# A state-space scan with a ternary layer: a new slot plan of its early and late stages, past values across chunks, and the addition behind the scan

## The diff under test

`EARLY` and the tables move: the projections to slots 15 and 0 (from 14), the steps of softplus and of the splits by up to a slot and a half later, the second half of the ternary layer to slots 12 to 14 (from 13 to 15). The statistics of the two tiles of a half are taken in two slots instead of one. The first softplus step (`relu_plus`) waits for the exponential alone. For the unit that opens a stream in the next chunk GpSimd makes the past value directly from the end of the stream's last states, into `carry`, instead of copying the end and multiplying later; where a batch opens there is neither past value nor addition. VectorE's addition for the next unit is issued right behind the scan, ahead of the work of place 0. The saves and loads move with their stages. `unit` and `ring` number the units from a table. Taking out the unused register form of `Chunk` is cut from the diff below.

```diff
-EARLY = 2
+EARLY = 1
...
+STATS = {4: (0, 0, 0), 5: (0, 0, 1), 8: (0, 1, 0), 9: (0, 1, 1), 11: (1, 0, 0), 12: (1, 0, 1), 14: (1, 1, 0), 15: (1, 1, 1)}
...
+PLACES = [(c, s) for c in range(NCH + 1) for s in range(UPC) if at(Chunk(c), s) is not None]
+NUMBER = {p: n for n, p in enumerate(PLACES)}
+UNITS = [at(Chunk(c), s) for c, s in PLACES]
+INNER = list(accumulate([0] + [ls > 0 for c, g, ls in UNITS]))
+ADDED = list(accumulate([0] + [ls > 0 or not c.opens for c, g, ls in UNITS]))
+
+
+def unit(ch, s):
+
+    return NUMBER[ch.off + s // UPC, s % UPC]
+
+
+def ring(ch, s, n):
+
+    return unit(ch, s) % n
+
+
+def has_past(c, ls):
+
+    return ls > 0 or not c.opens
+
+
+def crossings(c, g):
+
+    return STREAMS * (c.off - c.off // CPB - 1) + g + 1
...
+                if (ng, ls) == (0, 0):
+                    sp.wait_ge(S["c_out"], c.times(16, 16))
...
+                if s == 1 and nxt.exists():
+                    c_save(nxt)
...
-                if s == 7 and nxt.exists():
                     u_save(nxt, 0)
-                if s == 8 and nxt.exists():
-                    u_load(nxt, 0)
                 if s == 8 and two.exists():
                     load_xt(two)
                 if s == 9 and nxt.exists():
                     c_load(nxt, 0, 1, unit(i, 7) + 1)
+                    u_load(nxt, 0)
                 if s == 11 and nxt.exists():
                     c_load(nxt, 0, 2, unit(i, 9) + 1)
                     u_save(nxt, 1)
                 if s == 13 and nxt.exists():
                     c_load(nxt, 0, 3, unit(i, 11) + 1)
-                if s == 14 and (i + -1).exists():
-                    store(i + -1, 0)
-                if s == 12 and nxt.exists():
                     u_load(nxt, 1)
-                if s == 15 and two.exists():
-                    c_save(two)
+                if s == 14 and prev.exists():
+                    store(prev, 0)
                 if s == 15 and nxt.exists():
                     c_load(nxt, 1, 0, unit(i, 13) + 1)
...
             def take_past(i, s):
 
-                u = at(i, s + 2)
-                if u is None:
-                    return
-                c, g, ls = u
+                c, g, ls = at(i, s)
                 h, ng = g % H, g // H
-                rest = past[:, ring(i, s + 2, 2), :]
-                if ls == 0 and c.opens:
-                    nc.gpsimd.tensor_tensor(rest, zeros[:], zeros[:], ALU.mult).then_inc(S["past_ok"], 1)
-                    return
-                if ls == 0:
-                    pool.wait_ge(S["afirst_ok"], c.times(2, 1))
-                    pool.wait_ge(S["carry_ok"], c.times(STREAMS, g + 1 - STREAMS))
-                    end = carry[:, g, :]
-                else:
-                    if ls == NLS // 2:
-                        pool.wait_ge(S["afirst_ok"], c.times(2, 2))
-                    end = states[ring(i, s, 4)][:, :, LS - 1]
-                nc.gpsimd.tensor_tensor(rest, a_first[c.par][:, h, ng * G:(ng + 1) * G, ls], end,
-                                        ALU.mult).then_inc(S["past_ok"], 1)
+                end = states[ring(i, s, 4)][:, :, LS - 1]
+                if ls < NLS - 1:
+                    pool.wait_ge(S["afirst_ok"], c.times(2, 1 + (ls + 1) // QT))
+                    nc.gpsimd.tensor_tensor(past[:, ring(i, s + 2, 2), :], a_first[c.par][:, h, ng * G:(ng + 1) * G, ls + 1], end,
+                                            ALU.mult).then_inc(S["past_ok"], 1)
+                    pool.wait_ge(S["past_ok"], INNER[unit(i, s + 2) + 1])
+                elif (c + 1).exists() and not (c + 1).opens:
+                    pool.wait_ge(S["afirst_ok"], (c + 1).times(2, 1))
+                    nc.gpsimd.tensor_tensor(carry[:, g, :], a_first[(c + 1).par][:, h, ng * G:(ng + 1) * G, 0], end,
+                                            ALU.mult).then_inc(S["carry_ok"], 1)
+                    pool.wait_ge(S["carry_ok"], crossings(c + 1, g))
...
-                if s in (3, 7):
-                    first_products(c, (s - 3) // 4)
+                if s in (4, 7):
+                    first_products(c, (s - 4) // 3)
...
                     h = states[ring(i, s, 4)]
-                    pool.wait_ge(S["scan_ok"], n + 1)
+                    pool.wait_ge(S["scan_ok"], unit(i, s) + 1)
                     take_past(i, s)
-                    if i.reg is None and i.off == 0 and s == 2:
-                        take_past(i, 3)
-                    if ls == NLS - 1:
-                        nc.gpsimd.tensor_copy(carry[:, g, :], h[:, :, LS - 1]).then_inc(S["carry_ok"], 1)
                     pool.wait_ge(c_in[g // H][ls], c.times(16, 16))
-                    if ls == NLS - 1:
-                        pool.wait_ge(S["carry_ok"], c.times(STREAMS, g + 1))
-                    else:
-                        pool.wait_ge(S["past_ok"], unit(i, s + 2) + 1)
                     nc.gpsimd.tensor_tensor(h[:], h[:], c_all[:, g // H, ls], ALU.mult).then_inc(S["prod_ok"], 1)
...
-                if s == -1 and place == 1:
+                if (s, place) == (0, 1):
                     act.wait_ge(S["proj_ps"], c.times(1, 1))
-                    if c.reg is not None or c.off:
+                    if c.off:
                         act.wait_ge(S["c_out"], c.times(16))
                         act.wait_ge(S["z_ps"], c.times(2))
                     nc.scalar.activation(proj[:], misc[0][0:PROJ, :], ACT.Identity,
                                          bias=proj_bias[:]).then_inc(S["proj_ok"], 1)
-                if (s, place) == (0, 1):
+                if (s, place) == (1, 1):
                     exp_of(c, 0)
-                if (s, place) == (1, 0):
+                if (s, place) == (2, 0):
                     one_more(c, 0)
-                if (s, place) == (1, 1):
-                    log_of(c, 0)
-                if (s, place) == (2, 0):
                     b_part1(c)
                 if (s, place) == (2, 1):
+                    log_of(c, 0)
+                if (s, place) == (3, 0):
                     b_part2(c)
+                if (s, place) == (3, 1):
                     dt_copy(c, 0)
-                if (s, place) == (3, 0):
                     b_part3(c)
-                if (s, place) == (4, 0):
-                    first_exps(c, 0)
                 if (s, place) == (4, 1):
                     exp_of(c, 1)
+                if (s, place) == (5, 0):
                     u_part1(c, 0)
-                if (s, place) == (5, 0):
                     one_more(c, 1)
+                    first_exps(c, 0)
                 if (s, place) == (5, 1):
+                    log_of(c, 1)
+                if (s, place) == (6, 0):
                     u_part2(c, 0)
-                    log_of(c, 1)
-                if (s, place) == (6, 1):
+                if (s, place) == (7, 0):
                     u_part3(c, 0)
                     dt_copy(c, 1)
-                if (s, place) == (8, 0):
+                if (s, place) == (9, 0):
+                    u_part1(c, 1)
+                if (s, place) == (10, 0):
+                    u_part2(c, 1)
+                if (s, place) == (11, 0):
+                    u_part3(c, 1)
                     first_exps(c, 1)
-                    u_part1(c, 1)
-                if (s, place) == (9, 0):
-                    u_part2(c, 1)
-                if (s, place) == (10, 0):
-                    u_part3(c, 1)
...
-                if (s, place) == (7, 1):
+                if (s, place) == (7, 0):
...
+                    xn_transposed(c, 1)
                     rstd_of(c, 1, 0)
-                if (s, place) == (13, 0):
+                if (s, place) == (13, 1):
                     normalise_out(c, 0)
-                if (s, place) == (13, 1):
-                    xn_transposed(c, 1)
-                if (s, place) == (16, 0):
+                if (s, place) == (15, 1):
                     rstd_of(c, 1, 1)
-                if (s, place) == (17, 1):
+                if (s, place) == (16, 1):
                     normalise_out(c, 1)
...
             def add_past(i, s):
 
+                c, g, ls = at(i, s)
+                if not has_past(c, ls):
+                    return
                 n, r = unit(i, s), ring(i, s, 2)
                 first = dbx[r][:, :, :, 0]
-                dve.wait_ge(S["past_ok"], n + 1)
+                if ls:
+                    dve.wait_ge(S["past_ok"], INNER[n + 1])
+                    rest = past[:, r, :]
+                else:
+                    dve.wait_ge(S["carry_ok"], crossings(c, g))
+                    rest = carry[:, g, :]
                 dve.wait_ge(S["dbx_ok"], n + 1)
-                nc.vector.tensor_tensor(first, first, past[:, r, :].rearrange("p (b g) -> p b g", g=GB),
+                nc.vector.tensor_tensor(first, first, rest.rearrange("p (b g) -> p b g", g=GB),
                                         ALU.add).then_inc(S["first_ok"], 1)
...
-                    dve.wait_ge(S["first_ok"], n + 1)
```

(166 more changed lines are left out.)

4 lines of the change are left out of this document (1 added, 3 removed).

## What the kernel has to compute

```python
proj = x @ x_proj_w.T + x_proj_b                 # x: 4 batches x 2048 steps x 256 channels
dt_r, Bm, C = jnp.split(proj, [64, 64 + 16], axis=-1)
dt = softplus(dt_r @ dt_proj_w.T + dt_proj_b)
A = -exp(A_log)                                  # 256 channels x 16 states
dA = exp(einsum('bld,dn->bldn', dt, A))
dBX = (dt * x)[..., None] * Bm[:, :, None, :]
for i in range(int(math.log2(x.shape[1]))):      # h[l] = dA[l] * h[l-1] + dBX[l]
    ...
attn = einsum('bldn,bln->bld', h, C)
x = layernorm(x + attn)
x = layernorm(x + einsum('bsd,od->bso', x, ternary_quantize(weight) * alpha) + bias)
```

## Where the time went without the edit

| | |
|---|---|
| time, median of 3 runs | 909.73 us (908.8 to 909.87) |
| the profiled execution | 908.73 us, span 906.9 us |
| VectorE (DVE) busy | 762.5 us, 84% |
| TensorE (PE) busy | 724.2 us, 80% |
| GpSimd (POOL) busy | 677.8 us, 75% |
| ScalarE (ACT) busy | 606.0 us, 67% |
| scans (L689), 256 of them | 585.1 us, 2286 ns each |
| products with C (L410), 256 | 605.2 us, 2364 ns each |
| additions of past values (L677), 256 | 40.8 us, 159 ns each |
| mean granted TensorE clock | 0.944 |

### Profiler output for the unedited kernel

How to read it: one execution, slowest core, us unless ns; L and a number is a source line. 1 busy time by engine, 2 the same in 40 slices (tenths; PEclk the granted TensorE clock), 3 DMA queues, 4 the chain that set the end, 5 groups by cost and what they waited for, 6 DMA issues and landing times. The chain is left out here.

```text
span 906.9 us, 19671 instructions
## 1 busy us (share of the span) xinstructions
PE 724.2 (80%) x7202; PEld 616.5 (68%) x7202; DVE 762.5 (84%) x984; ACT 606.0 (67%) x1204; POOL 677.8 (75%) x651
## 2 busy tenths in 40 slices
PE   3357788797888879788887979798796979878885
PEld 1146677676777767677767767687776868777773
DVE  6149898989989898998989899898989889889981
ACT  3547486677758666875867687677767767676623
POOL 0038977787878778787878788787878878788980
PEclk8559999999999999999999999999999999999996
DMA  2796959595876949678784957778594877769100
GB/s 72 115 213 92 218 117 182 164 173 159 177 171 115 230 107 170 175 156 186 115 229 105 168 168 168 180 134 213 102 209 120 168 180 177 173 107 207 55 24 24
DMA packets 189061, 136.49 MB, mean 150 GB/s; under 512 B 85218, under 2 KB 168484, under 8 KB 188964
## 3 DMA queue, kind: packets, MB, share of 16 engines
q1 hardware_dynamic: 188964, 135.23, 68.7%
HBM read 111.59 MB, written 23.59 MB: 149 GB/s over the span
## 5 line engine op out<-in xcount | busy, mean ns | idle before, releaser
L410 POOL TENSOR_TENSOR states<-states,c_all 128x1024 f32<-128x1024 f32 x256 | 605.2, 2364 | 36.7
L689 DVE TENSOR_TENSOR_SCAN states<-decay,dbx 128x1024 f32<-128x1024 f32 x256 | 585.1, 2286 | 32.2 <-PE y L889 21.6
L861 PE MATMUL dbx<-b_diag,u_stack 128*128 128x64 bf16 x4096 | 282.5, 251 | 78.9 <-DVE states L689 57.7
L861 PEld LDWEIGHTS dbx<-b_diag,u_stack 128*128 128x128 bf16 x4096 | 251.9, 125 | 122.4 <-DVE states L689 65.6
L436 ACT ACTIVATE decay<-dtt,a_neg 128x508 f32<-128x508 f32 x512 | 333.9, 712 | 0.0
L889 PE MATMUL y<-ident,states 128*128 128x128 f32 x2048 | 277.4, 280 | 3.4 <-POOL states L410 3.4
L889 PEld LDWEIGHTS y<-ident,states 128*128 128x128 f32 x2048 | 241.2, 146 | 19.1 <-issue 8.9
L375 POOL TENSOR_TENSOR past<-a_first,states 128x8 f32<-128x8 f32 x192 | 41.6, 216 | 98.6 <-DVE states L689 97.7
L1002 PE MATMUL misc<-w_ffn,e_t 128*128 128x256 f32 x256 | 75.7, 420 | 0.0
L677 DVE TENSOR_TENSOR dbx<-dbx,past 128x8 f32<-128x8 f32 x256 | 40.8, 159 | 35.2 <-PE dbx L861 24.3
L514 ACT ACTIVATE a_first<-a_first 128x64 f32<-128x64 f32 x32 | 8.4, 263 | 88.4 <-POOL a_first L384 88.4
(11 more groups left out here) (73 smaller groups left out, 615.0 us busy)
## 6 DMA issues: line engine op xcount, KB each, us to landing
c_all<-c_scr SPq DMA_DIRECT2D x128, 512.0 KB, 7.6
u_stack<-u_scr SPq DMA_DIRECT2D x256, 128.0 KB, 5.2
u_scr<-u_parts SPq DMA_DIRECT2D x32, 384.0 KB, 6.0
xt<-in_x_t SPq DMA_DIRECT2D x16, 512.0 KB, 8.1
out_y<-xs SPq DMA_DIRECT2D x32, 256.0 KB, 4.5
b_diag<-b_scr SPq DMA_DIRECT2D x256, 8.0 KB
b_scr<-b_parts SPq DMA_DIRECT2D x16, 128.0 KB, 2.5
c_scr<-proj SPq DMA_DIRECT2D x16, 32.0 KB, 7.4
```

The source lines that it names most:

```text
L410: nc.gpsimd.tensor_tensor(h[:], h[:], c_all[:, g // H, ls], ALU.mult).then_inc(S["prod_ok"], 1)
L689: nc.vector.tensor_tensor_scan(out=states[r][:].rearrange("p g l -> p (g l)"), data0=decay[g][:, ls].rearrange("p g l -> p (g l)"), data1= ...
L861: last = nc.tensor.matmul(dbx[r][:, b, :, k * BL:(k + 1) * BL].rearrange("p g l -> p l g"), u_stack[c.par][:, blk, h * P:(h + 1) * P], b_d ...
```

## On the chip

The edit saved 4.0% of the run time.

The changed kernel takes 873.5 us (median of 4 runs, 871.66 to 873.86) against 909.26 us of the kernel before on the same chip: 0.9603 of it, 95% interval 0.9586 to 0.962, or 36 us less. 880 us was forecast.

A forecast was written before the change was run, and what follows sets the result against it. VectorE was taken to set the pace. Waits of 26.2 and 14.0 us, additions of 3.0 and a tail of 1.8 made 45 us; 15 were expected back, leaving 30: 880 us predicted, range 861 to 897.

The forecast's parts named there:

- VectorE sets the pace, and what can be won are its waits: Steady stretch: VectorE, busy 676.92 of 757 us, paces the kernel; the 80 us it stands still can be won.
- The wait on the second product ends, 26.2 us: VectorE's statistics wait on TensorE's second product, 14 times, up to 1.9 us; the product's earlier slot should save 26.2 us.
- The first softplus step's wait on ScalarE's w_t ends, 14.0 us: VectorE's first softplus step no longer waits for w_t, and the step that does sits a slot later: 14.0 us saved.
- A third of the gain, 15 us, comes back as waits on the sums: Of 45 us full gain, 15 us return as GpSimd's products and TensorE's fills and sums come due sooner, delaying scans.
- Besides the waits on the product and on w_t only 3.0 us of additions and 1.8 us in the tail: Sixteen additions at batch openings go, 3.0 us; the tail's transposed copy stops waiting behind rstd, shift and output, 1.8 us.
- Past values across chunks are off the path, but for the additions: GpSimd's 64 carry copies and 16 zero products go without gain; only VectorE's 16 dropped additions count, 3.0 us.
- The addition ahead of the other work could expose late fills and past values, 3 us a chunk: Strongest counter-case: softplus work no longer covers late inputs; 48 us new waits over 16 chunks, 913 us; slower given 0.09.

## Review

### Why the prediction's total held, and which of its steps did not

The main cause of the 36 us is that TensorE's second product of the ternary layer no longer comes last in the full slots 14 and 15. With the product, its transposes and the statistics put back in the changed kernel it took 901.1 us, 27.6 us more, and VectorE waited 2.4 us a chunk for the product again. With that one move made alone in the kernel before, it took 892.0 us, 18.6 us less. So the product's move carries between half and three quarters of the gain. Why the two runs differ was not taken apart; in the first the projections stand in slots 15 and 0, in the second in slot 14. The granted TensorE clock is not the cause: the changed kernel took 871.7 us at a mean of 0.953 and 873.9 at 0.977.

- *VectorE sets the pace, and what can be won are its waits.* Held in slots 10 to 0, where the time was won. VectorE was busy for 89% of the steady stretch before and is for 91% after. But in slots 1 to 9 of the changed kernel TensorE's order held VectorE back: VectorE's own time there, without waits, fell by 0.89 us a chunk, its waits rose by 0.91, and the stretch stayed as long. The Trainium skill, in "Perfetto Trace Analysis", section "Identifying the Most-Contended Engine", takes the engine with the highest occupancy as the one to work on, and in "Optimization Strategy" asks which semaphore its gaps wait for. This trace agrees: VectorE at 86% of the span is ahead of GpSimd's 77% and of TensorE's weight loads at 70%, and its gap behind the scan of slot 1 led to a step on TensorE worth 18.8 us.
- *The wait on the second product ends, 26.2 us.* Held, in the trace and by the two runs above.
- *The first softplus step's wait on ScalarE's w_t ends, 14.0 us.* The wait ended, but its gain did not come: the nine slots with the softplus steps take 29.54 us a chunk before and 29.55 after. TensorE's z, the input of softplus, was put ahead of the sum of states in slot 1 by the new plan; it waited there for ScalarE's copy of the projection, which now comes later than before, and the next scan waited 1.36 us a chunk for the sum. With z alone put behind the sum the kernel took 854.7 us, 18.8 us less, and those slots 27.99 us. The Trainium skill, in "PSUM — Partial Sum Buffer", section "Engine vs sequencer instructions", states that TensorE's matmuls start and complete in program order. This trace agrees: the sum started at 451.63 us, right behind z, which had started at 450.66 after a wait of 0.69 us.
- *A third of the gain, 15 us, comes back as waits on the sums.* The direction held; the size was wrong. The scans' wait on the sums grew from 19.9 to 48.3 us and a wait on decays of 11.4 us appeared, which was not foreseen: 39.8 us, four fifths of the 49.4 us of waits that ended; over the same 13 chunks it is 2.87 of 3.61 us a chunk. With the product's move made alone, 34.0 us of waits on the product and on past values ended, and 26.0 us came back on the sums.
- *Besides the waits on the product and on w_t only 3.0 us of additions and 1.8 us in the tail.* Too little, and this made up for the step above. The 9.2 us of waits on past values, which the sum left out, ended as well. VectorE's time from scan to scan without its waits fell from 47.28 to 45.84 us a chunk, 23 us over 16 chunks, and the tail fell by 4.3 us. The addition's place makes a part of the 1.44 us a chunk: made alone in the kernel before, it took 0.73 off; put back behind the other work in the changed kernel, it added 0.4, and the kernel took 870.9 us, no more than the changed one. Where the rest comes from no run took apart. One part that the trace shows is the shift of the layer norm, 317 ns on average before and 192 after, 64 times, 8 us; with the addition put back it took 176 ns, so the addition's place is not what keeps it short there.
- *Past values across chunks are off the path, but for the additions.* Held as far as the runs tell: with the old ones the kernel took 878.6 us, 5.1 us more, against 3.0, and the 95% intervals of the two kernels, each against its own kernel before, meet. The 9.2 us of waits on past values ended also with the product's move made alone.
- *The addition ahead of the other work could expose late fills and past values, 3 us a chunk.* It did not: additions waited 0.7 us for past values from 100 to 850 us, 9.2 before, and alone in the kernel before the addition's new place made 5 us less, not more.

So 30 us were forecast and 36 came, and that they lie so near is luck in part. By the trace 49.4 us of waits ended, where the sum held 40.2, and 39.8 came back, not 15; 23 us of VectorE's own time went, where the sum held 3.0, and 4.3 us of the tail, not 1.8, which together roughly make the 36 us. The two large errors are of opposite sign and not independent, as in slots 1 to 9 waits took the place of own time. What the softplus steps' move is worth by itself was not run.

### What to carry to other kernels

Where an in-order engine's slot holds more work than the engine that sets the pace gives it time for, look at what comes last there and who waits for it; moving that one step ahead, from the end of its slots to the start of earlier ones, was worth 18.6 us by itself. Then look at what each moved step now stands in front of: a step that has an input still to come, placed ahead of one that the pacing engine needs, cost 18.8 us here and one line to take out. Count how much of an ended wait comes back by the length of the stretch, from one fixed instruction to the next, not by the wait's own row, which was empty while its stretch was as long as before.

### What the runs showed that was not expected

The chain that ended last lay on GpSimd for 73% of the span after, as if GpSimd's products set the pace. Taking 18.8 us of TensorE's order out left that share at 74%: the chain did not show which exchange would save time. VectorE's row of waits, split by slot, did.

The shift of the layer norm, on 128x2 elements, does not take the same time everywhere, as VectorE's timeline before shows:

```profile
454.85 0.16 DVE L761 SCALAR_TENSOR_TENSOR shift<-moments,rstd 128x2 f32<-128x2 f32 x1
...
471.00 0.46 DVE L761 SCALAR_TENSOR_TENSOR shift<-moments,rstd 128x2 f32<-128x2 f32 x1
```

Here it took 0.16 us behind an addition and 0.46 straight behind a scan. But what stands ahead of it does not decide this. With the addition put back behind the other work in the changed kernel, the shift took 0.13 us straight behind a scan, and with the addition alone moved ahead in the kernel before, it took 0.40 us behind an addition:

```profile
440.31 0.13 DVE L756 SCALAR_TENSOR_TENSOR shift<-moments,rstd 128x2 f32<-128x2 f32 x1
...
419.06 0.40 DVE L761 SCALAR_TENSOR_TENSOR shift<-moments,rstd 128x2 f32<-128x2 f32 x1
```

What makes it longer stays open.
